# A pre-norm decoder layer on one core: four row operations moved from VectorE to GpSimd, row sums in one VectorE pass, all queues in a new order

## The chip, the cores and the metric

One core of one Trainium2 chip. The metric is the device time of one execution in microseconds, the median of several. The engines are TensorE (PE; PEld is its weight load), VectorE (DVE), ScalarE (ACT), GpSimd (POOL) and SyncE (SP, which here only issues DMAs). Each runs its own queue in the order in which the program lists it, and they meet at semaphores.

## The reference, cut to what matters

The input x is 32 sequences of 64 rows of 256 numbers, float32. Three sublayers follow, each added to x:

```python
x = x + attn(layernorm(x))                      # 16 heads of 16, causal, softmax over 64 keys
x = x + xattn(layernorm(x), ctx, mask)          # same heads on a context; scores clipped to +-50,
                                                # masked, softmax, output projection, times rs,
                                                # then a layernorm of that delta with gamma and beta
x = x + ffn(layernorm(x))                       # activations rounded to 8 bits a row, weights to
                                                # -1, 0, 1 times a scale; 256 -> 2 x 1024, silu(a)*b,
                                                # rounded again, 1024 -> 256
```

The row rounding is `round(x * 127 / max|x|)`, so it needs the largest magnitude of each row before the row can be rounded.

## The kernel before

The 2,048 rows are 16 tiles of 128 rows (two sequences each), numbered 0 to 15. All weights stay in SBUF. For every tile the program has some 85 steps, written as small functions `do_name(n)`: each waits for its inputs' semaphores, issues one instruction (on TensorE a group of matmuls) and raises a semaphore of its own. Below the functions each engine has one long written-out list of calls, which interleaves the steps of many tiles; that list is the engine's queue, and it alone sets the order. In TensorE's list there stand also bare waits, and `hold_clock(n, bank)` (L727), n matmuls of an identity whose result nobody reads. Which of the eight PSUM banks a step uses for a tile stands in the tables at the top (`XT_A`, `SC_A`, `UP_0` and so on).

Letters mark the sublayers: A the first attention, B the second, D the layernorm of its delta, C the feed-forward's norm. The steps that matter here, for one tile:

- A norm: VectorE takes `statsA`, `mvA` (mean and variance), GpSimd makes `vepsA` and `rstdA` = (variance + eps) to the power -0.5 (L292, L297), VectorE writes `xnA` = (x - mean) * rstd (L1065), and TensorE transposes it (`xn_t_A`). B is alike with `xnB` (L1112).
- First attention: TensorE writes scores for 16 heads into four PSUM banks, VectorE takes the row maximum `negmax` (L1070) and subtracts it in two halves `sub0`, `sub1`, ScalarE takes the exponential of each half into `probA` (128 rows x 16 heads x 64 keys). GpSimd then folds each half of the heads from 64 keys to 32 and from 32 to 16 (`fold32_0`, `fold16_0`, `fold32_1`, `fold16_1`, L302 to L317), VectorE sums the 16 that are left (`sumA`, L1087) and inverts the sum (`rsumA`), and GpSimd multiplies (`probN0`, `probN1`, L322 and L328). TensorE transposes the result, and ScalarE copies it out for the product with the values.
- `x1` = x + attention. GpSimd makes `x1b` = x1 + beta (L346) ahead of time for the end of the second attention.
- Second attention: scores, `expB` on ScalarE, `clip` on GpSimd (L350, 1,024 columns), product, `rsumB` and `onB` on VectorE, transposition, projection, then `yD`, `statsD`, `mvD`, `uD` on VectorE, `vepsD`, `rstdD` on GpSimd, and `x2` = uD * rstdD + x1b (L1151).
- Feed-forward: `statsC`, `mvC`, then `xcC` = x2 - mean (L1166) and its largest magnitude `amax` on VectorE, while GpSimd makes `vepsC` and `rstdC`. From both come small factors (`xclip`, `xrecip`, `sx`, `xmul`, `sx2`), and `xr` (tile `xrC`, L1202) rounds the row by adding a large constant. TensorE transposes and multiplies by the gate and up weights in two halves (`up0`, `up1`), ScalarE takes tanh, VectorE makes `u`, `h` and `hmax` for each half and five small factors, ScalarE rounds (`hr`, L588), TensorE transposes (`h_t`) and multiplies down (`down`), and VectorE adds x2 (`fin`, L1267).

Between the first tiles VectorE and ScalarE also sum, scale and round the feed-forward weights.

Of the kernel before, what the change touches and what calls it, by code (L numbers as in the profile page):

```python
# [70 lines left out]


def decoder_layer(nc, xs, ctxT, mask, wq1, wk1, wv1, wo1, wq2, wk2, wv2, wo2, vectors, wgu, wdn,
                  out):
    ctx = ExitStack()
    with ctx:
# [78 lines left out]
        def score_rows(banks):  # L155
# [20 lines left out]
            v1_done v1_00_ready v1_01_ready v1_10_ready v1_11_ready scores_done negmax_ready sub0_done  # L176
            sub1_done expA0_done expA1_done fold32_0_done fold16_0_done fold32_1_done fold16_1_done
            sumA_ready rsumA_ready probN0_ready probN1_ready p_t_0 p_t_1 pT0_ready pT1_ready pvA_done
            oTA_ready yA_done x1_ready statsB mvB vepsB rstdB xnB_ready xn_t_B xnT_B_ready q2_done
            qbd00_ready qbd01_ready qbd10_ready qbd11_ready k2_done kT0_ready kT1_ready v2_done v2_a_ready  # L180
            v2_b_ready stB_done expB_done clip_done pvB_done rsumB_ready onB_ready o_t_B oTB_ready yB_done
            yD_ready statsD mvD vepsD rstdD uD_ready x2_ready statsC mvC vepsC rstdC xcC_ready amax_ready
            xclip_ready xrecip_ready sx_ready xmul_ready sx2_ready xr_ready xq_t xqT_ready up0_done
            tanh0_done u0_done h0_done hmax0_done up1_done tanh1_done u1_done h1_done hmax1_done hs1_done
            hs2_done hs3_done hs4_done hr_done h_t hT_ready down_done fin_ready""".split()
        sems = {n: sem(n) for n in names}
        x_loaded = [sem(f"x_loaded_{k}") for k in range(6)]
# [1238 lines left out]
```

## Time and profile before

| | us |
|---|---|
| median of 3 runs | 299.45 (298.60 to 300.34) |
| the profiled execution | 298.17 |
| its span, first to last instruction | 296.4 |
| mean granted TensorE clock | 0.988 of full speed |

The span in 40 equal slices of 7.4 us, in tenths busy (9 is 90% or more), PEclk the granted clock in tenths:

```profile
PE   6899986999999999999999998999999999998835
DVE  2489996897999989596988998988898898999991
ACT  2376694869588986967787788787687777785543
POOL 7248779789665746555365473817465385611200
PEclk9999998999999999999999999999999999999998
```

Matmuls are pipelined and their ends are modelled, so a busy PE is not PE at its peak. A group of instructions has its busy time, the mean of one in ns, and the idle time of its engine just before them with what ended most of it. The chain of waits is followed back from the last instruction, at each step to what released it or to the instruction before it on its engine.

### The profile page before, as it was taken

The numbers are of one execution on the slowest core, as the hardware profiler recorded it, in microseconds if no ns is written. First come the engines' busy times: TensorE is split into PE (matmuls) and PEld (weight loads), VectorE is DVE, ScalarE is ACT, GpSimd is POOL, SyncE is SP. The second block draws the span as 40 slices with busy tenths as digits, with TensorE's granted clock in tenths as the row PEclk, the third lists the DMA queues.
The fourth block names the chain that finished last, engine by engine and source line by source line (L and its number), as shares of the span: only waits on it lengthen the run. The fifth ranks groups of instructions, "written<-read, shape, count | busy, mean of one in ns | idle before, by whom it ended". The sixth has DMA issues, their size and how long they took to land.

```text
span 296.4 us, 9353 instructions
## 1 busy us (share of the span) xinstructions
PE 272.2 (92%) x3727; PEld 216.9 (73%) x3744; DVE 251.6 (85%) x696; ACT 214.4 (72%) x469; POOL 164.7 (56%) x279
## 2 busy tenths in 40 slices
PE   6899986999999999999999998999999999998835
PEld 6787675787777777787786877786878768666524
DVE  2489996897999989596988998988898898999991
ACT  2376694869588986967787788787687777785543
POOL 7248779789665746555365473817465385611200
PEclk9999998999999999999999999999999999999998
DMA  6970100000100100020101010001010000000001
GB/s 223 404 314 22 39 20 0 20 20 2 38 21 2 54 20 22 17 56 18 39 2 35 4 38 2 20 20 38 2 37 2 25 15 3 18 3 20 18 20 35
DMA packets 8682, 12.66 MB, mean 43 GB/s; under 512 B 1088, under 2 KB 7232, under 8 KB 8384
## 3 DMA queue, kind: packets, MB, share of 16 engines
q1 hardware_dynamic: 7344, 10.10, 9.9%
q10 hardware_dynamic: 1296, 1.98, 1.9%
q8 instruction: 30, 0.49, 0.7%
q14 instruction: 12, 0.10, 0.1%
HBM read 9.97 MB, written 2.10 MB: 41 GB/s over the span
## 4 chain that ended last, share of the span: by engine, by line
PE 46%; DVE 31%; ACT 9%; issue 7%; POOL 6%; POOLq 0%; DVEq 0%
PE psum L669 12%; PE psum L675 11%; PE psum L681 7%; PE psum L715 4%; PE psum L723 3%; PE psum L697 3%; PE psum L729 3%; DVE negmax L1070 2%; DVE hmax L1232 2%; DVE wabs L1033 2%; ACT hr L588 2%; PE psum L707 2%; DVE hh L1222 2%; DVE hh L1207 1%; DVE x L1151 1%
## 5 line engine op out<-in xcount | busy, mean ns | idle before, releaser
L723 PE MATMUL psum<-wgu_q,xqT 128*128 128x512 bf16 x111 | 28.2, 379 | 2.5 <-issue 0.5
L588 ACT ACTIVATE hr<-hh,codedc,hsc 128x1024 f32<-128x1024 f32 x16 | 19.9, 1245 | 8.2 <-DVE hsc L1257 8.2
L350 POOL TENSOR_SCALAR probB<-expB,hi_all 128x1024 f32<-128x1024 f32 x16 | 18.9, 1181 | 10.6 <-ACT expB L562 10.5
L355 POOL TENSOR_SCALAR vepsD<-mvD 128x1 f32<-128x1 f32 x16 | 6.5, 406 | 29.3 <-DVE mvD L1138 29.1
L1070 DVE TENSOR_REDUCE negmax<-psum 128x16 f32<-128x1024 f32 x16 | 19.4, 1212 | 3.7 <-PE psum L697 3.6
L312 POOL TENSOR_TENSOR fold<-probA 128x256 f32<-128x256 f32 x16 | 11.8, 738 | 16.4 <-ACT probA L488 16.4
L715 PEld LDWEIGHTS psum<-vB,probB 128*64 128x64 f32 x512 | 16.5, 139 | 5.9 <-issue 4.2
L715 PE MATMUL psum<-vB,probB 128*64 128x34 f32 x512 | 18.3, 227 | 2.7 <-issue 2.5
L593 ACT ACTIVATE hT<-psum 128x1024 bf16<-128x1024 int16 x16 | 16.3, 1021 | 5.7 <-PE psum L681 5.6
L723 PEld LDWEIGHTS psum<-wgu_q,xqT 128*128 128x128 bf16 x128 | 11.4, 98 | 12.3 <-ACT xqT L573 0.9
L328 POOL TENSOR_TENSOR probN<-probA,rsumA 128x512 f32<-128x512 f32 x16 | 16.7, 1041 | 6.7 <-DVE rsumA L1092 6.5
L322 POOL TENSOR_TENSOR probN<-probA,rsumA 128x512 f32<-128x512 f32 x16 | 18.7, 1168 | 2.3 <-DVE rsumA L1092 2.3
L302 POOL TENSOR_TENSOR fold<-probA 128x256 f32<-128x256 f32 x16 | 11.9, 744 | 14.3 <-ACT probA L483 14.3
L681 PE MATMUL psum<-ident,probN 128*128 128x128 f32 x128 | 19.2, 277 | 0.3 <-POOL probN L322 0.2
L675 PE MATMUL psum<-xnTB,wq 128*128 128x128 f32 x128 | 19.1, 295 | 0.1
L669 PE MATMUL psum<-wdn_q,hT 128*128 128x256 bf16 x128 | 17.5, 282 | 1.6 <-ACT hT L593 1.6
L675 PEld LDWEIGHTS psum<-xnTB,wq 128*128 128x128 f32 x128 | 16.4, 200 | 2.6 <-issue 1.5
L675 PE MATMUL psum<-xnTA,wq 128*128 128x128 f32 x128 | 17.6, 281 | 0.6 <-ACT xnTA L441 0.6
L675 PE MATMUL psum<-ctx_sb,wk 128*128 128x128 f32 x128 | 17.6, 281 | 0.6 <-DVE hh L1227 0.5
L562 ACT ACTIVATE expB<-psum 128x1024 f32<-128x1024 f32 x16 | 16.4, 1023 | 1.8 <-PE psum L697 1.6
L669 PE MATMUL psum<-wv,ctx_sb 128*128 128x256 f32 x64 | 17.0, 388 | 0.5 <-ACT probT L498 0.5
L675 PEld LDWEIGHTS psum<-ctx_sb,wk 128*128 128x128 f32 x128 | 15.8, 191 | 2.2 <-DVE hh L1227 0.9
(156 smaller groups left out, 869.3 us busy)
## 6 DMA issues: line engine op xcount, KB each, us to landing
xin<-in_xs SPq DMA_DIRECT2D x16, 128.0 KB, 2.1
wgu_f<-in_wgu SPq DMA_DIRECT2D x1, 2048.0 KB, 13.8
out<-fin SPq DMA_DIRECT2D x16, 128.0 KB, 1.7
ctx_sb<-in_ctxT SPq DMA_DIRECT2D x13, 128.0 KB, 2.0
wdn_f<-in_wdn SPq DMA_DIRECT2D x1, 1024.0 KB, 15.5
vectors_sb<-in_vectors ACTq DMA_DIRECT2D x1, 514.5 KB, 7.9
wk<-in_wk SPq DMA_DIRECT2D x2, 256.0 KB, 5.4
wv<-in_wv ACTq DMA_DIRECT2D x2, 256.0 KB, 5.9
```

The source lines that it names most:

```text
L322: pool.tensor_tensor(probN(n)[:, 0:8], exp_rows(n)[:, 0:8], rsumA(n)[:, 0:8].unsqueeze(2).broadcast_to([P, H // 2, S]), ALU.mult)\
L328: pool.tensor_tensor(probN(n)[:, 8:16], exp_rows(n)[:, 8:16], rsumA(n)[:, 8:16].unsqueeze(2).broadcast_to([P, H // 2, S]), ALU.mult)\
L350: pool.tensor_scalar(probB(n)[:], expB(n)[:], hi_all[:, n:n + 1], E_LO, ALU.min, ALU.max)\
L562: act.activation(expB(n)[:], score_banks(SC_B[n]), ACT.Exp, scale=SCALE)\
L588: act.activation(hr(n)[:], hh(n)[:], ACT.Identity, bias=codedc[:], scale=hsc(n)[:, 2:3])\
L593: act.activation(hT(n)[:], bank_codes(H_T[n], F).rearrange("p (c t) -> p c t", c=FC), ACT.Copy, bias=-float(CODE))\
L669: last = pe.matmul(dst, x[:, c, :], w[:, c, :], start=(c == 0), stop=(c == n - 1))
L675: last = pe.matmul(dst[:, o * P:(o + 1) * P], w[:, c, o * P:(o + 1) * P], x[:, c, :], start=(c == 0), stop=(c == CC - 1))
L681: last = pe.transpose(dst[:, c * P:(c + 1) * P], src[:, c * P:(c + 1) * P], idt[:])
L715: last = pe.matmul(bank(k)[h * S:(h + 1) * S, n * VW:(n + 1) * VW], prob[:, n % PC, (n // PC) * P + h * S:(n // PC) * P + (h + 1) * S], v[ ...
L723: last = pe.matmul(bank(k), x[:, c, :], wgu_q[:, c, f0:f0 + HALF], start=(c == 0), stop=(c == CC - 1))
L1070: dve.tensor_reduce(negmax(n)[:].rearrange("p (r m) -> p r m", r=PC), score_rows(SC_A[n]), AX.X, ALU.max, negate=True)\
```

## The change

- `xnA`, `xnB`, `xcC` and `xr` become steps of GpSimd, with the same arithmetic, each one tensor_scalar of 128x256. GpSimd's order for a norm becomes veps, rstd, xn; for C it is mostly xcC, veps, rstd and later xr, for tile 15 vepsC, xcC, rstdC, xr.
- The four folds and their tiles go. `sumA` waits for both exponentials and reduces all of probA, 128x1024 to 128x16, in one VectorE instruction.
- `x1` of tile n waits for `x1b` of tile n - 4, whose input buffer it overwrites; `statsA` waits for `mvA` of two tiles before.
- Waits that another one covers are dropped (for `kbd0`, `v1_10`, `scores`, `stB`), and a few stand at another step.
- Every engine's list of calls is new, SyncE's too, and so are all bank tables. TensorE's list has 212 dummy matmuls in place of 150: the opening 64 as before, and 28, 15, 13, 46, 15, 16, 15 near the end in place of 10, 46, 15, 15. At the opening TensorE now takes v2(0) first, and k2(0), k2(1), v2(1) and the projections of tile 1 ahead of scores(0).

The core of the diff:

```diff
-        fold32, fold16 = ring("fold32", [P, H, 32]), ring("fold16", [P, H, 16])
...
-            def do_fold32_0(n):
-                pool.wait_ge(sems["expA0_done"], n + 1)
-                pool.tensor_tensor(fold32(n)[:, 0:8], exp_rows(n)[:, 0:8, 0:32], exp_rows(n)[:, 0:8, 32:64], ALU.add)\
-                    .then_inc(sems["fold32_0_done"], 1)
...
+            def do_xnA(n):
+                pool.wait_ge(sems["rstdA"], n + 1)
+                if n >= 2:
+                    pool.wait_ge(sems["xn_t_A"], n - 1)
+                pool.tensor_scalar(xnA(n)[:], xin(n)[:], mvA(n)[:, 0:1], rstdA(n)[:], ALU.subtract, ALU.mult)\
+                    .then_inc(sems["xnA_ready"], 1)
...
+            def do_xnB(n):
+                pool.wait_ge(sems["rstdB"], n + 1)
+                pool.tensor_scalar(xnB(n)[:], x1(n)[:], mvB(n)[:, 0:1], rstdB(n)[:], ALU.subtract, ALU.mult)\
+                    .then_inc(sems["xnB_ready"], 1)
...
+            def do_xcC(n):
+                pool.wait_ge(sems["mvC"], n + 1)
+                pool.tensor_scalar(xcC(n)[:], x2(n)[:], mvC(n)[:, 0:1], None, ALU.subtract)\
+                    .then_inc(sems["xcC_ready"], 1)
+
+            def do_xr(n):
+                pool.wait_ge(sems["xmul_ready"], n + 1)
+                pool.tensor_scalar(xrC(n)[:], xcC(n)[:], sx(n)[:, 1:2], CODED, ALU.mult, ALU.add)\
+                    .then_inc(sems["xr_ready"], 1)
...
             def do_sumA(n):
-                dve.wait_ge(sems["fold16_0_done"], n + 1)
-                dve.wait_ge(sems["fold16_1_done"], n + 1)
-                dve.tensor_reduce(sumA(n)[:], fold16(n)[:], AX.X, ALU.add)\
+                dve.wait_ge(sems["expA0_done"], n + 1)
+                dve.wait_ge(sems["expA1_done"], n + 1)
+                dve.tensor_reduce(sumA(n)[:], probA(n)[:].rearrange("p r (m k) -> p (r m) k", k=S), AX.X, ALU.add)\
                     .then_inc(sems["sumA_ready"], 1)
...
             def do_x1(n):
                 dve.wait_ge(sems["yA_done"], n + 1)
+                if n >= 4:
+                    dve.wait_ge(sems["x1b_ready"], n - 3)
```

VectorE's list from onB(15) to x2(15), before:

```python
do_onB(15); do_hmax0(13); do_u1(13); do_xcC(14); do_h1(13); do_amax(14); do_hmax1(13); do_fin(12); do_yD(15)
do_hs1(13); do_statsD(15); do_hs2(13); do_xclip(14); do_mvD(15); do_hs3(13); do_hd(13); do_uD(15)
do_hs4(13); do_xrecip(14); do_sx(14); do_xmul(14); do_sx2(14); do_xr(14); do_x2(15)
```

and after:

```python
do_onB(15); do_sx2(13); do_xmul(13); do_hk(13); do_h1(12); do_hmax0(12); do_hmax1(12); do_fin(11); do_hs1(12)
do_x2(14); do_hs2(12); do_yD(15); do_statsC(14); do_hs3(12); do_hd(12); do_mvC(14); do_hs4(12); do_statsD(15)
do_mvD(15); do_u1(13); do_amax(14); do_h1(13); do_xclip(14); do_hmax1(13); do_u0(13); do_xrecip(14); do_sx(14)
do_h0(13); do_xmul(14); do_sx2(14); do_hmax0(13); do_hk(14); do_hs1(13); do_uD(15); do_hs2(13); do_fin(12)
do_hd(13); do_x2(15)
```

## Rows read from the trace of the kernel before

**Rows 1.** The page's first part: busy us, share of the span, instructions.
```profile
PE 272.2 (92%) x3727; PEld 216.9 (73%) x3744; DVE 251.6 (85%) x696; ACT 214.4 (72%) x469; POOL 164.7 (56%) x279
```

**Rows 2.** The chain of waits: by engine; then by line, 50 to 100, 150 to 200.
```profile
PE 46%; DVE 31%; ACT 9%; issue 7%; POOL 6%; POOLq 0%; DVEq 0%
...
by line: PE psum L669 30.4%; PE psum L675 26.3%; PE psum L681 15.0%; PE psum L697 7.5%; PE psum L723 7.5%; PE psum L707 6.1%; PE psum L715 4.2%; PE psum L688 2.9%; issue 1.0%
...
by line: issue 9.8%; DVE negmax L1070 6.8%; PE psum L675 4.5%; POOL rstdD L360 3.6%; DVE hh L1222 3.6%; DVE x L1151 3.5%; PE psum L669 3.3%; POOL fold L302 2.9%; DVE hh L1227 2.8%; DVE hmax L1217 2.6%; DVE scA L1081 2.5%; PE psum L697 2.5%;
```

**Rows 3.** Windows: stretch and length in us, busy us (instructions) by engine, clock, DMA.
```profile
40.00:50.00 10.00, 6.87 (x100) 5.83 (x99) 7.37 (x15) 7.91 (x12) 9.76 (x11) 0.95 0.01 2
...
120.00:140.00 20.00, 18.79 (x274) 16.01 (x276) 14.59 (x42) 16.22 (x34) 11.25 (x19) 1.00 0.10 28
...
240.00:260.00 20.00, 19.61 (x289) 15.66 (x290) 17.87 (x61) 14.66 (x32) 11.99 (x19) 1.00 0.03 9
```

**Rows 4.** Groups of VectorE: busy us, mean ns, idle before and its releaser.
```profile
L1070 DVE TENSOR_REDUCE negmax<-psum 128x16 f32<-128x1024 f32 x16 | 19.4, 1212 | 3.7 <-PE psum L697 3.6
...
L1217 DVE TENSOR_REDUCE hmax<-hh 128x1 f32<-128x512 f32 x16 | 10.7, 667 | 0.0
...
L1065 DVE TENSOR_SCALAR xnA<-xin,mvA,rstdA 128x256 f32<-128x256 f32 x16 | 8.8, 551 | 3.4 <-POOL rstdA L297 3.3
L1166 DVE TENSOR_SCALAR xcC<-x,mvC 128x256 f32<-128x256 f32 x16 | 8.6, 537 | 0.2
L1112 DVE TENSOR_SCALAR xnB<-x,mvB,rstdB 128x256 f32<-128x256 f32 x16 | 8.4, 524 | 0.5 <-POOL rstdB L339 0.3
...
L1087 DVE TENSOR_REDUCE sumA<-fold 128x16 f32<-128x256 f32 x16 | 6.5, 408 | 2.0 <-POOL fold L317 1.9
...
L1202 DVE TENSOR_SCALAR xrC<-xcC,sx 128x256 f32<-128x256 f32 x16 | 6.0, 376 | 0.0
```

**Rows 5.** Groups of GpSimd, same columns.
```profile
L350 POOL TENSOR_SCALAR probB<-expB,hi_all 128x1024 f32<-128x1024 f32 x16 | 18.9, 1181 | 10.6 <-ACT expB L562 10.5
...
L302 POOL TENSOR_TENSOR fold<-probA 128x256 f32<-128x256 f32 x16 | 11.9, 744 | 14.3 <-ACT probA L483 14.3
L312 POOL TENSOR_TENSOR fold<-probA 128x256 f32<-128x256 f32 x16 | 11.8, 738 | 16.4 <-ACT probA L488 16.4
L346 POOL TENSOR_TENSOR x1b<-x,vectors_sb 128x256 f32<-128x256 f32 x16 | 11.8, 736 | 6.8 <-DVE x L1151 5.4 <-DVE x L1097 1.3
...
L307 POOL TENSOR_TENSOR fold<-fold 128x128 f32<-128x128 f32 x16 | 8.8, 548 | 1.1
L317 POOL TENSOR_TENSOR fold<-fold 128x128 f32<-128x128 f32 x16 | 7.7, 478 | 0.7
...
L365 POOL TENSOR_SCALAR vepsC<-mvC 128x1 f32<-128x1 f32 x16 | 4.0, 253 | 3.9 <-DVE mvC L1161 3.9
```

**Rows 6.** Timeline around 132 us: start us, us, instruction; VectorE's two, then GpSimd's two.
```profile
131.66 1.33 DVE L1151 SCALAR_TENSOR_TENSOR x<-uD,rstdD,x1b 128x256 f32<-128x256 f32 x1
...
133.90 1.24 DVE L1166 TENSOR_SCALAR xcC<-x,mvC 128x256 f32<-128x256 f32 x1
...
131.66 1.04 POOL L328 TENSOR_TENSOR probN<-probA,rsumA 128x512 f32<-128x512 f32 x1
...
133.88 1.11 POOL L350 TENSOR_SCALAR probB<-expB,hi_all 128x1024 f32<-128x1024 f32 x1
```

**Rows 7.** Timeline of VectorE at the end: onB, x2 and fin of tile 15.
```profile
269.84 0.41 DVE L1122 TENSOR_TENSOR onB<-psum,rsumB 128x256 f32<-128x256 f32 x1
...
276.38 0.48 DVE L1151 SCALAR_TENSOR_TENSOR x<-uD,rstdD,x1b 128x256 f32<-128x256 f32 x1
...
293.71 0.48 DVE L1267 SCALAR_TENSOR_TENSOR fin<-psum,hsc,x 128x256 f32<-128x256 f32 x1 [2.48 <-PE psum L669]
```

**Rows 8.** Windows near the end, columns as in rows 3.
```profile
284.00:287.00 3.00, 0.00 (x0) 0.00 (x0) 3.00 (x11) 1.24 (x1) 0.00 (x0) 1.00 0.00 0
...
289.00:291.00 2.00, 2.00 (x13) 1.51 (x12) 0.33 (x2) 1.24 (x1) 0.00 (x0) 0.50 0.00 0
```

More of the change, by code:

```diff
@@ L73, in decoder_layer @@
+H_T = (0, 6, 2, 1, 5, 7, 2, 7, 5, 7, 7, 5, 2, 6, 1, 2)
+DOWN = (4, 5, 2, 1, 6, 0, 6, 5, 3, 7, 7, 5, 2, 6, 1, 2)
+W_SUM = 0
+BV_T = 0
+BV_Y = 6
 def decoder_layer(nc, xs, ctxT, mask, wq1, wk1, wv1, wo1, wq2, wk2, wv2, wo2, vectors, wgu, wdn,
@@ L175, in decoder_layer @@
             statsA mvA vepsA rstdA xnA_ready xn_t_A xnT_A_ready k1_done qT_ready kbd0_ready kbd1_ready
[L176 to L185, printed above, removed]
+            v1_done v1_01_ready v1_10_ready v1_11_ready scores_done negmax_ready sub0_done sub1_done
+            expA0_done expA1_done sumA_ready rsumA_ready probN0_ready probN1_ready p_t_0 p_t_1 pT0_ready
+            pT1_ready pvA_done oTA_ready yA_done x1_ready statsB mvB vepsB rstdB x1b_ready xnB_ready xn_t_B
+            xnT_B_ready q2_done qbd00_ready qbd01_ready qbd10_ready qbd11_ready k2_done kT0_ready kT1_ready
+            v2_done v2_a_ready v2_b_ready stB_done expB_done clip_done pvB_done rsumB_ready onB_ready o_t_B
+            oTB_ready yB_done yD_ready statsD mvD vepsD rstdD uD_ready x2_ready statsC mvC vepsC rstdC
+            xcC_ready amax_ready xclip_ready xrecip_ready sx_ready xmul_ready sx2_ready xr_ready xq_t
+            xqT_ready up0_done tanh0_done u0_done h0_done hmax0_done up1_done tanh1_done u1_done h1_done
+            hmax1_done hs1_done hs2_done hs3_done hs4_done hr_done h_t hT_ready down_done fin_ready""".split()
         sems = {n: sem(n) for n in names}
@@ new lines, in _ @@
+            do_up0(13)
+            hold_clock(28, 7)
+            do_h_t(12)
+            hold_clock(15, 7)
+            do_down(12); do_xq_t(14)
+            hold_clock(13, 7)
+            pe.wait_ge(sems["fin_ready"], 13); do_up1(14); do_up0(14); do_h_t(13); do_xq_t(15); do_down(13)
+            pe.wait_ge(sems["h1_done"], 15); do_up0(15); do_up1(15)
+            hold_clock(46, 4)
+            pe.wait_ge(sems["h0_done"], 16); do_h_t(14)
+            hold_clock(15, 7)
+            do_down(14)
@@ L1059, in do_mvA @@
                     .then_inc(sems["mvA"], 1)
-            def do_xnA(n):
-                dve.wait_ge(sems["rstdA"], n + 1)
-                if n >= 2:
-                    dve.wait_ge(sems["xn_t_A"], n - 1)
-                dve.tensor_scalar(xnA(n)[:], xin(n)[:], mvA(n)[:, 0:1], rstdA(n)[:], ALU.subtract, ALU.mult)\
-                    .then_inc(sems["xnA_ready"], 1)
             def do_negmax(n):
@@ L1108, in do_mvB @@
                     .then_inc(sems["mvB"], 1)
-            def do_xnB(n):
-                dve.wait_ge(sems["rstdB"], n + 1)
-                dve.tensor_scalar(xnB(n)[:], x1(n)[:], mvB(n)[:, 0:1], rstdB(n)[:], ALU.subtract, ALU.mult)\
-                    .then_inc(sems["xnB_ready"], 1)
             def do_rsumB(n):
@@ L1162, in do_mvC @@
                     .then_inc(sems["mvC"], 1)
-            def do_xcC(n):
-                dve.wait_ge(sems["mvC"], n + 1)
-                dve.tensor_scalar(xcC(n)[:], x2(n)[:], mvC(n)[:, 0:1], None, ALU.subtract)\
-                    .then_inc(sems["xcC_ready"], 1)
             def do_amax(n):
@@ L1198, in do_sx2 @@
                     .then_inc(sems["sx2_ready"], 1)
-            def do_xr(n):
-                dve.wait_ge(sems["xmul_ready"], n + 1)
-                dve.tensor_scalar(xrC(n)[:], xcC(n)[:], sx(n)[:, 1:2], CODED, ALU.mult, ALU.add)\
-                    .then_inc(sems["xr_ready"], 1)
             def do_u0(n):
```

681 lines of the change are left out of this document (328 added, 353 removed).

## The prediction

> **What bounds the kernel now.** I read the page's first part, then its chain of waits, then the chain stretch by stretch, then the windows, and only then the groups of instructions. The first part is to show that two engines are close together: TensorE (PE) busy 272.2 us and VectorE (DVE) 251.6 us of a span of 296.4 us, with GpSimd (POOL) at 164.7 us, the least loaded [rows 1]. The profiled execution took 298.17 us, so 1.8 us lie around the span; it is 1.3 us under the median of the runs, 299.45 us.
>
> A busy share does not say which engine sets the end, so the chain comes next. Over the whole span PE has 46% of it, DVE 31%, ACT 9%, POOL 6% [rows 2]. By stretch it changes hands [rows 2]: from 50 to 100 us the chain is PE alone; from 150 to 200 us its largest lines are negmax, rstdD, h and x2 work, DVE and POOL, with single PE lines at 2.5 to 4.5%. So the kernel has stretches that only TensorE's own queue sets, where a lighter DVE is worth nothing, and stretches in which TensorE waits for results of DVE or POOL. The windows agree: from 240 to 260 us PE is busy 19.6 of 20 us, from 120 to 140 us 18.8, from 40 to 50 us (the weights are quantised there) only 6.9 of 10 [rows 3]. The end is a third regime, latency of one tile: from 284 to 287 us PE has no instruction at all [rows 8].
>
> **VectorE's work.** Four operations of 128x256 leave it: xnA 551 ns, xnB 524, xcC 537, xrC 376 [rows 4], together 1,988 ns a tile, 31.8 us over 16 tiles. One gets longer: sumA reduced 256 columns in 408 ns and now reduces the whole 1,024 of probA. No row has that form. From below stands the 512-column reduce of hmax, 667 ns; from above the 1,024-column negmax, which reads PSUM, 1,212 ns. The slope from 256 to 512 columns (259 ns) carried on gives 1,185 to 1,200, next to negmax, so I take 1,210: +0.80 us a tile, +12.8 us. Net VectorE: -31.8 + 12.8 = -19.0 us of busy time (bounds -27.7 with 667 ns, -19 with negmax). How much of it counts? The chain holds 31% of 296.4 us = 91.9 us of DVE's 251.6, that is 0.365 us of chain for each us of work [rows 1, 2]. -19.0 x 0.365 = **-6.9 us**. Bounds: nothing, if those waits only pass to PE, and -13 us if the stretches on which DVE decides shrink by twice its mean share.
>
> **GpSimd's work.** Four folds leave, 744 + 738 + 548 + 478 ns [rows 5], 2.51 us a tile, 40.2 us. Four tensor_scalar of 128x256 arrive. From below stands the one-column tensor_scalar vepsC, 253 ns; from above x1b, 256 columns with two inputs, 736 ns. The clip is the same kind of instruction with 1,024 columns, 1,181 ns; a quarter of the way from 253 to 1,181 is 485 ns, which I take. 64 x 0.485 = 31.0 us, so GpSimd gets 9.2 us lighter (bounds -24 and +6.9). It has 6% of the chain, 17.8 us for 164.7 us of work, 0.11 a us: **-1.0 us** (bounds -2.6 and +0.7).
>
> **The waits that move.** VectorE no longer stands at rstdA (3.4 us idle ahead of xnA [rows 4]); nearly all of that is at the start, where TensorE runs its opening dummy matmuls anyway, so I count nothing. x1 now also waits for x1b of four tiles before; x1b is three engine steps ahead in the queue of a tile long past, and I count nothing; if that cover were gone, x1, statsB and mvB of the newer tile and all of DVE's queue would stand behind one 736 ns x1b. The row sum starts after the second exp and no longer after a fold of each half (at least 744 + 548 ns behind the last exp, then 408); now 1,210 ns on one engine. That is shorter by 0.5 us for each tile and is already in the two sums. On the other side xnA, xnB, xcC and xr stand in GpSimd's queue behind probN (about 1.04 us each, two a tile [rows 6]) and the clip; who waits for them is the transposes, thus TensorE. Cost between 0 and 16 x 3 x half a 1.04 us operation = 25 us if nothing covers it; POOL is idle 44% of the span and the order interleaves, so I take it as contained in the next term.
>
> **The order.** Every engine's queue is written anew, and the masks of PSUM banks with it. This is the largest unknown. If all the time that PE stands free from 40 to 260 us at the rate of the window 120 to 140 (1.2 us in 20) went, the gain would be 13 us; loss side below. What I can work out is the end. Between onB(15) and x2(15) DVE's queue held 22 instructions, and x2(15) started 6.5 us after onB(15) [rows 7]. Now 36 stand between them, nine of 512 columns (0.67 us as hmax, less what neighbours overlap, 0.6), eight of 256 (0.4) and nineteen small ones (an estimate of 0.13 each): 11 us, 4 us more. That work is taken from earlier, so onB(15) should come earlier by as much when DVE paced the stretch before, and by nothing when PE did. I charge a third, **+1.5 us** (bounds -10, most of the 13, and +9, the 4 us whole and a fifth of the 25 us above). The opening changes too: v2(0), k2(0) and the projections of tile 1 now go through TensorE ahead of scores(0), so DVE's first negmax comes later; the same matmuls are due anyway, and the bounds hold it.
>
> **The last tile.** After x2(15): veps, then xcC, then rstd on one queue, where xcC lay beside them: +0.49 us. xr on GpSimd instead of DVE: 0.485 for 0.376 and one more hand-over of about 0.1: +0.2. Against it 46 dummy matmuls now fill TensorE's gap ahead of h_t(14). In the profile PE was empty from 284 to 287 us, and from 289 to 291 us the granted clock was 0.50, the lower level of 1.2 GHz, with down(14) and the start of h_t(15) in it [rows 8]. Those 2.0 us of matmuls would be 1.0 us at the upper level; about half of that stood ahead of h_t(15) on the path, the rest hid under hr(15) on ScalarE: **-0.5 us**. Together **+0.2 us**.
>
> **Sum.** 298.2 - 6.9 - 1.0 + 1.5 + 0.2 = 292.0 us for a profiled execution; the median stood 1.3 us above it, so **293 us**, 2.1% faster.
>
> **A shared port.** The timeline shows VectorE and GpSimd holding each other up: xcC at 133.90 took 1.24 us and ended with the clip that GpSimd had begun at 133.88; x2 at 131.66 took 1.33 us beside probN of the same start [rows 6]; the fourth moved operation, xrC, mostly alone, averages 376 ns, xcC 537. The Trainium skill, "SBUF — State Buffer", section "Who interferes with whom", says that a VectorE instruction in a two-port mode, or with two SBUF inputs against a reading GpSimd instruction, and the GpSimd instruction shut each other out for a whole instruction, whichever started first. Taken with rows: xnA, xnB and xcC stand 484 ns above three times xrC's 376 (1,612 - 1,128), 7.7 us over 16 tiles, and I read that excess as such waiting. My sum lets it vanish with the move. By the rule it can come back on uD and x2, which keep two SBUF inputs and now meet 64 new reading instructions of GpSimd in place of 64 folds; then VectorE gains 11.3 us instead of 19.0, 4.1 on the chain, and the time is 292.0 + 2.8 + 1.3 = 296 us.
>
> **Rivals.** (a) TensorE's queue decides everywhere, as it does from 50 to 100 us. For it: PE is at 92%, and its work is not lighter but longer by 62 dummies. Against: the chain of 150 to 200 us. VectorE's relief is then hidden: 299.5, give or take 1.2. Chance 0.13. (b) The port rule as above: 296. Chance 0.15, inside "faster". (c) Slower, by the tail: nothing is won in the middle (PE paces it), onB(15) ends at 270 us as now [rows 7], and the DVE work that the new order has left behind it adds 4.0 us, the last tile 0.7: 299.45 + 4.7 = 304. It decides as soon as onB(15) ends later than 265.5. For it: such a tail is latency, not rate. Against: DVE's queue up to onB(15) is lighter by nearly the whole 19 us and by those 4 us on top. Chance 0.24. (d) The change does more than its sum, because the order was badly fitted to real durations and the 1.2 in 20 us vanish too: about 285. Chance 0.10. That the change doesn't do what it says can't be: the instructions are moved in the code. (e) My forecast, 293, own range 290 to 297: 0.38.
>
> **How the numbers follow.** Faster by over 0.5% (below 297.95; 0.5% is about what a measurement can tell here): 0.38 + 0.15 + 0.10 less a little of each for the edge = 0.62. Within 0.5%: 0.13. Slower: 0.25. The range runs from 284 (d) to 304 (c), with 0.1 left out on either side.
>
> **What would show it.** Right: DVE near 233 us busy, sumA near 1.2 us, POOL near 155 us with the moved operations near 0.48, x2's mean still 0.6 or less, DVE's share of the chain below 25%, onB(15) done before 265.5 us. Wrong: uD and x2 longer than now (port); PE idle ahead of transposes with POOL named as releaser (GpSimd's queue); onB(15) near 270 (tail); PE alone in the chain and the time unchanged.

## The result

Slower: 306.56 us (median of four runs, 304.61 to 309.09) against 299.02 us for the kernel before in the same series. The ratio is 1.0253, with a 95% interval from 1.021 to 1.0296. The forecast was 293, with a range from 284 to 304. The profiled execution is the slowest of the four, 309.09 us, with a span of 307.1 us (before 296.4), 10.7 us more; the medians differ by 7.5. What is read from this trace is thus some 2.5 us larger than in a median execution.

The first part of the page of the kernel after (columns as in [rows 1]), and the first line of its chain of waits:

```profile
PE 277.1 (90%) x3788; PEld 223.2 (73%) x3806; DVE 238.9 (78%) x632; ACT 215.8 (70%) x469; POOL 184.6 (60%) x279
...
DVE 33%; PE 29%; POOL 25%; issue 7%; DMA 3%; ACT 2%; ACTq 0%; DVEq 0%; POOLq 0%
```

VectorE did get lighter, 251.6 to 238.9 us. But GpSimd, forecast at 155, went up from 164.7 to 184.6 us [rows 1], and its share of the chain from 6 to 25% [rows 2]. Its groups, after, say where that sits:

```profile
L336 POOL TENSOR_SCALAR xnB<-x,mvB,rstdB 128x256 f32<-128x256 f32 x16 | 22.0, 1378 | 0.9
L302 POOL TENSOR_SCALAR xnA<-xin,mvA,rstdA 128x256 f32<-128x256 f32 x16 | 20.4, 1277 | 3.4 <-PE psum L679 2.7
L366 POOL TENSOR_SCALAR xcC<-x,mvC 128x256 f32<-128x256 f32 x16 | 15.1, 941 | 4.5 <-DVE mvC L1160 4.4
L371 POOL TENSOR_SCALAR xrC<-xcC,sx 128x256 f32<-128x256 f32 x16 | 7.6, 478 | 15.9 <-DVE sx L1186 15.4
L341 POOL TENSOR_SCALAR probB<-expB,hi_all 128x1024 f32<-128x1024 f32 x16 | 17.9, 1121 | 19.8 <-ACT expB L559 19.8
```

Four instructions of the same kind and shape were forecast at 485 ns each. The one that multiplies and adds takes 478 ns; the one that subtracts alone 941; the two that subtract and multiply 1,277 and 1,378, more than the clip with four times the columns. Together they are 65.1 us where the sum had 31.0.

Who waits for them, from the list of waits of the kernel after (engine and line, what it waited for: us in total, times, longest):

```profile
PE psum L679 <- POOL xnB L336: 8.1, 10, 3.3
DVE amax L1165 <- POOL xcC L366: 5.8, 8, 1.3
PEld psum L679 <- POOL xnB L336: 5.1, 3, 3.7
DVE amax L1171 <- POOL rstdC L361: 4.9, 7, 1.8
```

TensorE's transposes of xnB stand still for GpSimd, 8.1 us where they waited 1.6 us for xnB on VectorE before, and VectorE stands still for the centring. The waits of PE and PEld can lie in the same gap and are not added up. The longest single wait is in the timeline of after near 48 us (start, length, instruction; in brackets idle time before it and its releaser):

```profile
44.55 1.39 DVE L1053 TENSOR_SCALAR wgu_q<-wgu_f 128x2048 bf16<-128x2048 f32 x1
44.83 1.87 POOL L324 TENSOR_TENSOR rstdB<-vepsB,nhalf 128x1 f32<-128x1 f32 x1
...
47.49 1.21 DVE L1053 TENSOR_SCALAR wgu_q<-wgu_f 128x2048 bf16<-128x2048 f32 x1
47.56 2.37 POOL L336 TENSOR_SCALAR xnB<-x,mvB,rstdB 128x256 f32<-128x256 f32 x1
...
49.98 0.69 PE L679 MATMUL psum<-ident,xnB 128*128 128x128 f32 x2 [3.32 <-POOL xnB L336]
```

The xnB that started at 47.56 beside a quantising pass of VectorE took 2.37 us instead of some 1.23, and TensorE had stood empty for 3.32 us when it came. Two windows of that place (columns as in [rows 3]):

```profile
48.00:52.00 4.00, 2.02 (x8) 1.93 (x9) 2.22 (x5) 1.10 (x3) 3.81 (x5) 0.60 0.10 33
50.00:55.00 5.00, 5.00 (x45) 3.83 (x46) 1.09 (x3) 3.81 (x5) 4.73 (x8) 0.50 0.00 0
```

So the gap is paid again: after it TensorE is busy for all 5 us at a granted clock of 0.50, its lower level of 1.2 GHz, and does 2.5 us worth of work. The kernel before has a dip there too, a shorter one:

```profile
50.00:55.00 5.00, 5.00 (x54) 4.18 (x53) 4.93 (x8) 2.83 (x9) 4.49 (x5) 0.76 0.00 0
```

In this window the lower clock costs the kernel after 1.3 us more than it cost before (5 us times 0.76 less 0.50).

The end, VectorE's onB, x2 and fin of tile 15 in after. The first row, onB(15), stood at 269.84 before [rows 7] and starts at 275.62 now; the other two:

```profile
286.95 0.48 DVE L1150 SCALAR_TENSOR_TENSOR x<-uD,rstdD,x1b 128x256 f32<-128x256 f32 x1
...
304.45 0.48 DVE L1256 SCALAR_TENSOR_TENSOR fin<-psum,hsc,x 128x256 f32<-128x256 f32 x1 [3.44 <-PE psum L667]
```

That splits the 10.7 us of span: 5.8 were lost up to onB(15), 4.8 between onB(15) and x2(15) (11.3 us against 6.5), and 0.2 from x2(15) to fin(15) (17.5 against 17.3).

### The profile page after: what moved, and what is told of

The parts are those of the page before. It is cut to its first block, busy times and chain, and to the rows that moved or that the text cites. A ratio compares the mean times of both kernels' runs of the same rounds, so it can differ in the third digit from the quotient of the medians.

```text
span 307.1 us, 9426 instructions
## 1 busy us (share of the span) xinstructions
PE 277.1 (90%) x3788; PEld 223.2 (73%) x3806; DVE 238.9 (78%) x632; ACT 215.8 (70%) x469; POOL 184.6 (60%) x279
## 4 chain that ended last, share of the span: by engine, by line
DVE 33%; PE 29%; POOL 25%; issue 7%; DMA 3%; ACT 2%; ACTq 0%; DVEq 0%; POOLq 0%
PE psum L667 9%; PE psum L673 8%; POOL xnB L336 5%; PE psum L679 5%; POOL xcC L366 3%; DVE negmax L1072 3%; PE psum L721 3%; DMA wv<-in_wv 3%; POOL rstdB L324 2%; PE psum L695 2%; DVE sumA L1089 2%; POOL probB L341 2%; DVE x L1150 2%; DVE hh L1216 2%; POOL probN L313 2%
## 5 line engine op out<-in xcount | busy, mean ns | idle before, releaser
L341 POOL TENSOR_SCALAR probB<-expB,hi_all 128x1024 f32<-128x1024 f32 x16 | 17.9, 1121 | 19.8 <-ACT expB L559 19.8
L336 POOL TENSOR_SCALAR xnB<-x,mvB,rstdB 128x256 f32<-128x256 f32 x16 | 22.0, 1378 | 0.9
L302 POOL TENSOR_SCALAR xnA<-xin,mvA,rstdA 128x256 f32<-128x256 f32 x16 | 20.4, 1277 | 3.4 <-PE psum L679 2.7
L313 POOL TENSOR_TENSOR probN<-probA,rsumA 128x512 f32<-128x512 f32 x16 | 16.9, 1055 | 8.9 <-DVE rsumA L1094 8.9
L679 PEld LDWEIGHTS psum<-ident,probN 128*128 128x128 f32 x128 | 14.8, 143 | 8.9 <-issue 2.7
L721 PEld LDWEIGHTS psum<-wgu_q,xqT 128*128 128x128 bf16 x128 | 12.4, 101 | 12.2 <-issue 2.1
L1089 DVE TENSOR_REDUCE sumA<-probA 128x16 f32<-128x1024 f32 x16 | 19.4, 1210 | 2.1 <-ACT probA L482 2.1
L307 POOL TENSOR_TENSOR probN<-probA,rsumA 128x512 f32<-128x512 f32 x16 | 16.9, 1059 | 5.9 <-DVE rsumA L1094 5.9
L331 POOL TENSOR_TENSOR x1b<-x,vectors_sb 128x256 f32<-128x256 f32 x16 | 11.7, 731 | 13.0 <-DVE x L1150 11.2
L667 PE MATMUL psum<-wo,oTB 128*128 128x256 f32 x64 | 18.5, 415 | 0.0
L667 PE MATMUL psum<-wv,xnTA 128*128 128x256 f32 x64 | 18.3, 410 | 0.0
## 6 DMA issues: line engine op xcount, KB each, us to landing
wgu_f<-in_wgu SPq DMA_DIRECT2D x1, 2048.0 KB, 13.4
```

The costliest lines, as they stand in the source:

```text
L302: pool.tensor_scalar(xnA(n)[:], xin(n)[:], mvA(n)[:, 0:1], rstdA(n)[:], ALU.subtract, ALU.mult)\
L313: pool.tensor_tensor(probN(n)[:, 8:16], exp_rows(n)[:, 8:16], rsumA(n)[:, 8:16].unsqueeze(2).broadcast_to([P, H // 2, S]), ALU.mult)\
L336: pool.tensor_scalar(xnB(n)[:], x1(n)[:], mvB(n)[:, 0:1], rstdB(n)[:], ALU.subtract, ALU.mult)\
L341: pool.tensor_scalar(probB(n)[:], expB(n)[:], hi_all[:, n:n + 1], E_LO, ALU.min, ALU.max)\
L667: last = pe.matmul(dst, x[:, c, :], w[:, c, :], start=(c == 0), stop=(c == n - 1))
L679: last = pe.transpose(dst[:, c * P:(c + 1) * P], src[:, c * P:(c + 1) * P], idt[:])
```

## The experiments

Times are medians in us. "Ratio" is to the kernel before on the same chip, with its 95% interval; a difference of two ratios is turned into time with 299 us.

**m_forms: what the form of the instruction costs.** To the kernel before, 52 tensor_scalar are appended on GpSimd behind the last tile, when nothing else runs; only their durations are read.

```diff
+            pool.wait_ge(sems["fin_ready"], NT)
+            for _ in range(4):
+                step(pool.tensor_scalar(out_m[:, 0:256], in_m[:, 0:256], mvA(0)[:, 0:1], mvA(1)[:, 0:1], ALU.subtract, ALU.mult))
...
```

> The kernel before, with 52 tensor_scalar instructions on GpSimd appended after the last tile, one after the other while all other engines are idle: thirteen forms, four times each, at 256 or 512 columns (P is a per-partition scalar from a tile). Theory F (the operation decides): GpSimd's subtract is slow, so at 256 columns 'subtract P, mult P' takes about 1.23 us and 'subtract P' alone about 0.94 us even with no other engine running, while 'add P, mult P', 'mult P, add P', 'mult P, add constant', 'min P, max constant' all take about 0.48 us. Rival Q (two per-partition scalars decide): 'add P, mult P' and 'mult P, add P' take 1.23 us too, and one scalar with nothing behind it 0.94. Rival R (VectorE holds GpSimd up at a shared port): alone, every form takes about 0.48 us.

Measured, GpSimd's groups of m_forms (busy us, mean ns):

```profile
L437 POOL TENSOR_SCALAR th<-hr,mvA 128x512 f32<-128x512 f32 x4 | 8.3, 2072 | 0.4
L441 POOL TENSOR_SCALAR th<-hr,mvA 128x512 f32<-128x512 f32 x4 | 6.2, 1560 | 0.4
L417 POOL TENSOR_SCALAR th<-hr,mvA 128x256 f32<-128x256 f32 x4 | 4.9, 1226 | 16.7 <-DVE fin L1296 16.4
L425 POOL TENSOR_SCALAR th<-hr,mvA 128x256 f32<-128x256 f32 x4 | 3.7, 927 | 0.4
L427 POOL TENSOR_SCALAR th<-hr,mvA 128x256 f32<-128x256 f32 x4 | 3.7, 923 | 0.4
L423 POOL TENSOR_SCALAR th<-hr,mvA 128x256 f32<-128x256 f32 x4 | 3.7, 922 | 0.4
L433 POOL TENSOR_SCALAR th<-hr 128x256 f32<-128x256 f32 x4 | 3.4, 848 | 0.3
L439 POOL TENSOR_SCALAR th<-hr,mvA 128x512 f32<-128x512 f32 x4 | 3.1, 767 | 0.4
L421 POOL TENSOR_SCALAR th<-hr,mvA 128x256 f32<-128x256 f32 x4 | 2.2, 554 | 0.4
L419 POOL TENSOR_SCALAR th<-hr,mvA 128x256 f32<-128x256 f32 x4 | 2.2, 554 | 0.4
L429 POOL TENSOR_SCALAR th<-hr,mvA 128x256 f32<-128x256 f32 x4 | 1.9, 478 | 0.4
L431 POOL TENSOR_SCALAR th<-hr,mvA 128x256 f32<-128x256 f32 x4 | 1.9, 473 | 0.4
```

| operations (operands) | ns at 256 columns | at 512 | ns a further column |
|---|---|---|---|
| subtract, mult (two per-row values) | 1,226 (L417) | 2,072 (L437) | 3.3 |
| add, mult, and mult, add (two per-row values) | 554 (L419, L421) | 767 (L439, mult, add) | 0.83 |
| subtract, add or mult alone (one per-row value) | 922 to 927 (L423 to L427) | 1,560 (L441, subtract) | 2.5 |
| subtract alone (a constant) | 848 (L433) | | |
| mult, add (per-row value, constant) | 478 (L429) | | |
| min, max (per-row value, constant) | 473 (L431) | | |

So it is the form, not a neighbour: the engine was alone here, and 1,226, 922 and 478 are the floors of xnA, xcC and xrC in the kernel. The one pair with a subtraction that was measured is slow. A single operation is slow whichever it is, as rival Q alone had said (its other half, that two per-row values make a pair slow, is ruled out by the 554 ns), so xcC gains nothing by becoming an addition, only by becoming a pair.

**a_add: the fast pair in place.** The kernel after with one word changed in three lines; its output differs from the reference's.

```diff
-                pool.tensor_scalar(xnB(n)[:], x1(n)[:], mvB(n)[:, 0:1], rstdB(n)[:], ALU.subtract, ALU.mult)\
+                pool.tensor_scalar(xnB(n)[:], x1(n)[:], mvB(n)[:, 0:1], rstdB(n)[:], ALU.add, ALU.mult)\
```

> The changed kernel with subtract replaced by add in xnA, xnB and xcC on GpSimd and nothing else changed; its output is not the reference's, since the mean is added where it should be taken off. Theory F: xnA and xnB fall from 1.28 and 1.38 us to about 0.5, xcC from 0.94 to 0.5, GpSimd loses some 34 us of busy time (185 to 151), the waits of TensorE for xnB go, and the kernel takes 292 to 298 us, that is 0.975 to 0.997 of the kernel before. Rival O (the new order and its tail decide): the durations may fall, the time stays at 303 to 307 us, ratio 1.015 to 1.025. Rival Q or R: durations stay and so does the time.

Measured: 294.94, ratio 0.9856 (0.9831 to 0.988). xnA 620 ns, xnB 610, xcC still 945; GpSimd 164.4 us busy. TensorE's waits for xnB fall from 8.1 to 3.1 us. One word in each of two norms is worth 11.9 us and turns the change from slower to 1.4% faster than before; the word in xcC changed nothing, where a fall to 0.5 us had been expected. The order, the row sum and the move itself are all in this kernel, so together they are a gain once the pair is a fast one.

**a_ma: the same arithmetic as a product and a sum, the extra terms made on GpSimd.** A one-column instruction ahead of each norm makes -mean * rstd, and one ahead of xcC makes -mean.

```diff
+            def do_nbB(n):
+                pool.wait_ge(sems["rstdB"], n + 1)
+                pool.tensor_scalar(nbB(n)[:], mvB(n)[:, 0:1], rstdB(n)[:], -1.0, ALU.mult, ALU.mult)\
...
-                pool.tensor_scalar(xnB(n)[:], x1(n)[:], mvB(n)[:, 0:1], rstdB(n)[:], ALU.subtract, ALU.mult)\
+                pool.tensor_scalar(xnB(n)[:], x1(n)[:], rstdB(n)[:], nbB(n)[:], ALU.mult, ALU.add)\
```

> The changed kernel with the same result by other operations: GpSimd makes nb = -mean*rstd in a one-column instruction and xn = x*rstd + nb (mult, add), and for the centring nb = -mean and x2 + nb. 48 one-column instructions more. Theory F: xnA and xnB about 0.5 us plus 0.22 to 0.3 for nb, GpSimd at about 165 us busy, time 294 to 300 us (0.98 to 1.00). Rival Q: mult and add with two per-partition scalars stay at 1.23 us, GpSimd grows, time 308 to 312. Rival O: 304 to 308.

Measured: 310.29, ratio 1.0377 (1.034 to 1.0414), the slowest of the variants of after, though xnB is down to 575 ns and GpSimd to 177.7 us busy. The 294 to 300 us expected from the form alone were missed; the time lies in the range given for rival Q, whose reason (two per-row values are slow) m_forms and xnB's 575 ns rule out. From GpSimd's groups and from its list of waits:

```profile
L382 POOL TENSOR_SCALAR xcC<-x,nbC 128x256 f32<-128x256 f32 x16 | 15.7, 980 | 1.5
L342 POOL TENSOR_SCALAR nbB<-mvB,rstdB 128x1 f32<-128x1 f32 x16 | 5.6, 353 | 1.4
L301 POOL TENSOR_SCALAR nbA<-mvA,rstdA 128x1 f32<-128x1 f32 x16 | 4.3, 266 | 1.3
L377 POOL TENSOR_SCALAR nbC<-mvC 128x1 f32<-128x1 f32 x16 | 3.9, 244 | 5.7 <-DVE mvC L1176 4.7
...
DVE amax L1181 <- POOL xcC L382: 10.2, 10, 1.7
PE psum L695 <- POOL xnB L347: 7.5, 6, 3.8
```

The 48 small instructions take 13.8 us, each between a statistic and the norm that TensorE waits for. Why they cost more than the slow form did is the question of n_pad below.

**a_neg: the same arithmetic, the means negated by VectorE.**

```diff
+            def do_nmB(n):
+                dve.wait_ge(sems["mvB"], n + 1)
+                dve.tensor_scalar(nmB(n)[:], mvB(n)[:, 0:1], -1.0, None, ALU.mult)\
...
-                pool.tensor_scalar(xnB(n)[:], x1(n)[:], mvB(n)[:, 0:1], rstdB(n)[:], ALU.subtract, ALU.mult)\
+                pool.tensor_scalar(xnB(n)[:], x1(n)[:], nmB(n)[:], rstdB(n)[:], ALU.add, ALU.mult)\
...
-                pool.tensor_scalar(xcC(n)[:], x2(n)[:], mvC(n)[:, 0:1], None, ALU.subtract)\
+                pool.tensor_scalar(xcC(n)[:], x2(n)[:], nmC(n)[:], 1.0, ALU.add, ALU.mult)\
```

> The changed kernel with the same result by fast forms: VectorE negates the three means (48 one-column instructions behind mvA, mvB, mvC, about 0.13 us each, 3 to 6 us of VectorE), GpSimd computes (x + (-mean)) * rstd with add, mult and centres with (x + (-mean)) * 1.0. Theory F (the form of the GpSimd instruction made the change slow): xnA and xnB near 0.6 us, xcC near 0.5 us where the variant with add alone had 0.94, GpSimd at 157 us or less, time 291 to 298 us, 0.975 to 0.995 of the kernel before. Rival S (this order is so tight that any instruction added anywhere costs its own length, as the 48 on GpSimd did): 299 us or more.

Measured: 295.31, ratio 0.9866 (0.9812 to 0.992), 1.3% faster than the kernel before, and faster than after. Its page's first part, four of its groups, its wait for xnB, the two windows shown of after, and x2 and fin of tile 15:

```profile
PE 272.1 (93%) x3806; PEld 218.9 (75%) x3806; DVE 243.8 (83%) x680; ACT 214.5 (73%) x469; POOL 157.2 (54%) x279
...
L339 POOL TENSOR_SCALAR xnB<-x,nmB,rstdB 128x256 f32<-128x256 f32 x16 | 10.9, 679 | 0.9
L304 POOL TENSOR_SCALAR xnA<-xin,nmA,rstdA 128x256 f32<-128x256 f32 x16 | 8.9, 556 | 3.6 <-PE psum L682 2.9
L369 POOL TENSOR_SCALAR xcC<-x,nmC 128x256 f32<-128x256 f32 x16 | 7.9, 491 | 6.3 <-DVE nmC L1178 5.2
L1124 DVE TENSOR_SCALAR nmB<-mvB 128x1 f32<-128x1 f32 x16 | 2.5, 154 | 0.6
...
PE psum L682 <- POOL xnB L339: 3.1, 2, 1.7
...
48.00:52.00 4.00, 3.52 (x44) 3.19 (x28) 3.77 (x9) 4.00 (x7) 3.73 (x5) 1.00 0.05 18
50.00:55.00 5.00, 3.19 (x32) 2.87 (x31) 1.91 (x3) 3.48 (x11) 4.92 (x8) 1.00 0.00 0
...
273.16 0.48 DVE L1163 SCALAR_TENSOR_TENSOR x<-uD,rstdD,x1b 128x256 f32<-128x256 f32 x1
...
290.33 0.48 DVE L1274 SCALAR_TENSOR_TENSOR fin<-psum,hsc,x 128x256 f32<-128x256 f32 x1 [3.43 <-PE psum L670]
```

48 instructions of 154 ns on VectorE buy 29.8 us of GpSimd's (57.5 to 27.7 us for the three groups). TensorE is fed near 48 us, so the clock stays up. That one gap is not the whole: in after the onB of tile 0 starts 4.7 us later than here, that of tile 8 7.4 and that of tile 15 13.4 us later (275.6 against 262.2), so most of the loss is gathered behind it, tile by tile. x2(15) comes 10.9 us behind onB(15), nearly as late as in after (11.3). The new order's longer tail is still there, and still the kernel is faster.

**n_A, n_B, n_C: which of the three it was.** a_neg's edit in one norm or the centring alone.

> The kernel after with the fast pair (VectorE negates the mean, GpSimd adds and multiplies) in the first norm xnA alone; xnB and xcC stay as they are. The fast pair in all three gave 295.3 us against 306.6 with none, a gap of about 11.5 us. Theory S (GpSimd's time as a sum: xnA is a third of what is saved, 16 x 0.65 = 10 of 26 us): about 302, ratio about 1.01. Theory M (the operation that TensorE waits for decides, and that is xnB: 21 us of waits against under 1 for xnA, which is made tiles ahead): 305 to 307, ratio 1.02 or more. Expected: Theory M, with a gain at the start at most, 304 to 307.

> The same with the fast pair in the second norm xnB alone. Theory S: 302, ratio 1.01. Theory M: most of the gap, 297 to 299, ratio below 1.0, TensorE's waits for xnB from 21 us to below 5. Expected: 298 to 301.

> The same with the fast pair in the centring xcC alone (here subtract alone, 941 ns, becomes add and mult by 1.0). Theory S: 16 x 0.35 = 5.6 of 26 us, so 304, ratio 1.017. Theory M: the centring delays the largest magnitude and the rounding, on which TensorE's last tile waits, so the tail alone gains, about 1 us: 305 to 306. The two are close here; the waits for xcC (5.8 us of VectorE's idle time) should go in both.

| | ratio (95%) | GpSimd's group, us | gain on after, us | us gained for each us | onB(15) |
|---|---|---|---|---|---|
| after | 1.0253 (1.021 to 1.0296) | | | | 275.6 |
| n_A, 305.33 us | 1.0206 (1.0163 to 1.025) | xnA 20.4 to 8.8 | 1.4 | 0.12 | 271.6 |
| n_B, 297.96 us | 0.9969 (0.9941 to 0.9998) | xnB 22.0 to 9.8 | 8.5 | 0.70 | 264.3 |
| n_C, 303.70 us | 1.0173 (1.014 to 1.0206) | xcC 15.1 to 7.8 | 2.4 | 0.33 | 270.8 |
| a_neg, 295.31 us | 0.9866 (0.9812 to 0.992) | all three 57.5 to 27.7 | 11.6 | 0.39 | 262.2 |

The gains are net of the 16 negations (2.5 us) that each variant adds to VectorE. The three add up to 12.3 us, near the 11.6 of all together. For the norms theory M held and theory S (each us of GpSimd counts the same, 302 us for either) did not: for nearly the same time of GpSimd xnB is worth several times xnA. The factor itself is loose, 8.5 us give or take 1.5 against 1.4 give or take 1.8 by the intervals, so xnA's gain may be nothing. The lists of waits say the same: of the 8.1 us that TensorE waits for xnB in after, 7.0 are left in n_A and 3.9 in n_B (the 21 us in the expectations are more than this list has). xnA is made tiles ahead of its use. For the centring theory M missed: n_C was expected at 305 to 306 from the tail alone and came out at 303.7, which is what theory S gave (304). n_B lies at the lower edge of what was expected of it (298 to 301).

**n_pad: the same small instructions, but behind.** a_neg with 48 one-column instructions more, whose results nobody reads.

```diff
+            def do_padB(n):
+                pool.tensor_scalar(padB(n)[:], nhalf[:], -1.0, None, ALU.mult)
...
-            do_rstdA(0); do_vepsA(1); do_xnA(0); do_rstdA(1); do_xnA(1); do_vepsA(2); do_rstdA(2); do_xnA(2)
+            do_rstdA(0); do_vepsA(1); do_xnA(0); do_padA(0); do_rstdA(1); do_xnA(1); do_padA(1); do_vepsA(2); do_rstdA(2); do_xnA(2); do_padA(2)
```

> The version with the fast pair in all three (295.3 us), with 48 one-column GpSimd instructions more, each right behind an xnA, xnB or xcC and read by nobody; the version where such instructions stood ahead of the norms and were waited for took 310.3. Theory Q (the instructions GpSimd issues are paid wherever they stand, since its queue sets the pace: 48 x 0.25 to 0.35 us = 12 to 17 us): 305 to 312, ratio 1.02 or more. Theory L (only what lies between the statistics and TensorE's transpose is paid): 295 to 299, ratio at most 1.0. Expected: between, nearer L, about 300.

Measured: 299.68, ratio 1.0039 (1.0009 to 1.007), where 300 was expected. The pads take 12.4 us (287, 258 and 230 ns each) and cost 5.2 us: 0.42 for each us, nobody waiting for them. In a_ma 13.8 us of the same kind of instruction stood ahead of the norm; against a_neg it is 15.3 us slower, of which its one-operation xcC explains 2.4 (the figure of n_C). The other 12.9 are 0.93 for each us, and VectorE even had 7.4 us less to do there. So GpSimd's queue is tight enough that even what nobody awaits costs. That a step between a statistic and the transpose costs about double is worked out from these two versions, which differ also in where the mean is negated; no run moved the same 48 instructions from behind to ahead.

**a_vec: the new order, the four operations back on VectorE,** at the times at which GpSimd began them.

```diff
-            def do_xnB(n):
-                pool.wait_ge(sems["rstdB"], n + 1)
-                pool.tensor_scalar(xnB(n)[:], x1(n)[:], mvB(n)[:, 0:1], rstdB(n)[:], ALU.subtract, ALU.mult)\
...
+            def do_xnB(n):
+                dve.wait_ge(sems["rstdB"], n + 1)
+                dve.tensor_scalar(xnB(n)[:], x1(n)[:], mvB(n)[:, 0:1], rstdB(n)[:], ALU.subtract, ALU.mult)\
...
```

> The changed kernel with xnA, xnB, xcC and xr back on VectorE, each set into VectorE's list where, by the trace of the changed kernel, GpSimd began it; everything else (order, one-pass row sum, dummy matmuls) as changed. VectorE gets 30 us of work back. Theory F: the placing on GpSimd cost more than VectorE's relief is worth, so 296 to 302 us (0.99 to 1.01). Rival O (the order is at fault): 308 to 314 us, since VectorE is loaded again and the order stays.

Measured: 307.27, ratio 1.0259 (1.0231 to 1.0288), the same as after and between the two ranges expected (296 to 302 if GpSimd's work is at fault, 308 to 314 if the order is). VectorE 256.6 us busy, GpSimd 123.6, the chain 52% VectorE. Against this kernel, taking four operations from VectorE, 25.0 us here, gave nothing in the slow form and 12.0 us in the fast one (a_add), 0.48 for each us. But this kernel is no clean measure of the order without the move, for its places were chosen from the trace of after. The xnB of tile 1 stands in VectorE's queue behind a quantising pass, and TensorE waits longer for it than for any xnB in after:

```profile
51.17 0.69 PE L657 MATMUL psum<-ident,xnB 128*128 128x128 f32 x2 [5.43 <-DVE xnB L1057]
```

Over the whole kernel TensorE waits 7.9 us for xnB, as in after, and from 50 to 55 us the granted clock is 0.50 here as well.

**b_sum: the kernel before with the row sum in one pass and nothing else.**

```diff
-            def do_fold32_0(n):
...
-                dve.tensor_reduce(sumA(n)[:], fold16(n)[:], AX.X, ALU.add)\
+                dve.tensor_reduce(sumA(n)[:], probA(n)[:].rearrange("p r (m k) -> p (r m) k", k=S), AX.X, ALU.add)\
```

> The kernel before with only the folds dropped and the row sum in one VectorE pass over 1,024 columns. VectorE +12.8 us, GpSimd -40 us. Where VectorE decides (0.365 of its time on the chain) that costs 4.7 us and the shorter way from exp to row sum gives part back: 299 to 304 us. Rival (the fold chain was what VectorE waited for): 294 to 298 us.

Measured: 307.60, ratio 1.0259 (1.0214 to 1.0305), above the 299 to 304 us expected: 7.7 us slower for the 12.8 us that VectorE's group sumA gained, 0.60 for each us, even with 40.2 us of folds gone from GpSimd. VectorE's share of the chain rises from 31 to 46%; GpSimd's stays at 6%, though a quarter of its work is gone. By itself, in an order made for the folds, this part of the change is a loss. a_vec has the same work on the same engines in the new order and the same ratio, 1.0259 (the intervals leave 1.6 us open). With the four operations in the places that a_vec gives them the new order buys nothing that shows; what it would be worth with better places was not tried.

**b_pool and b_pool_add: the kernel before, its order and its folds, with the four operations moved,** in the slow and in the fast pair (the output of the second differs from the reference's). TensorE also waits for VectorE's step ahead of the moved one, which the old order had covered.

```diff
+            def do_xnB(n):
+                pool.wait_ge(sems["rstdB"], n + 1)
+                pool.tensor_scalar(xnB(n)[:], x1(n)[:], mvB(n)[:, 0:1], rstdB(n)[:], ALU.subtract, ALU.mult)\
...
-            do_v1(1); do_xn_t_A(2)
+            do_v1(1); pe.wait_ge(sems["negmax_ready"], 1); do_xn_t_A(2)
...
```

> The kernel before with only the four operations moved to GpSimd (subtract as in the change), each set into GpSimd's list where VectorE began it in the trace; folds, row sum and order as before; TensorE's transposes of the moved tiles also wait for the VectorE step that stood ahead of each. Theory F: GpSimd gets 16 x (1.23 + 1.23 + 0.93 + 0.48) = 62 us more and reaches some 225 us busy; time 308 to 320 us. Rival O (the order of the change is what cost): 295 to 302 us.

> The kernel before with only the four operations moved to GpSimd and subtract replaced by add, so that its output is not the reference's. Theory F: xnA and xnB near 0.6 us, GpSimd near 207 us; the time falls by 6 to 14 us against the same kernel with subtract, to 297 to 306 us. Rival O: no difference between the two, both near 300.

Measured: 329.41 (ratio 1.0989, 1.0936 to 1.1041) and 311.07 (1.0377, 1.0331 to 1.0423). Both are slower than expected (308 to 320 and 297 to 306). GpSimd is busy 223.7 and 202.3 us, with 42% and 36% of the chain. The slow pair costs 18.3 us here for 21.4 us of busy time, 0.86 a us, where it costs 0.59 in after (11.9 for 20.2). With the folds beside it even the fast pair loses 3.8% against the kernel before, and without them, in the new order, it wins 1.4% (a_add). That the folds had to go for the move to pay, and that the row sum's loss is the price of room on GpSimd, is the likeliest reading. It is argued and not shown, since the two kernels differ in their order as well, and no run had the move without the folds in the old order.

## Why the prediction failed

The runs split the change into steps, from one kernel to the next. The first and the last step are one edit each. The two between hang on the places that a_vec chose; only their sum, -12.0 us from b_sum to a_add against a forecast of -6.5, is free of them.

| step | kernels | us | forecast |
|---|---|---|---|
| row sum in one pass, folds gone | before, b_sum | +7.7 | +4.7 VectorE, -4.4 GpSimd |
| new order | b_sum, a_vec | 0.0 | +1.5 and +0.2 |
| four operations moved, fast pair in both norms | a_vec, a_add | -12.0 | -11.6 VectorE, +3.4 GpSimd |
| subtraction in the norms | a_add, after | +11.9 | 0 |
| together | | +7.6 | -6.2 |

- **GpSimd's work: the step that failed.** The prediction wrote "a quarter of the way from 253 to 1,181 is 485 ns, which I take", for all four. That was right for xrC alone (478). The mean of the four is 1,018 ns. The bound from above, 736 ns, was wrong with it: three of the four lie above, since every row used was a form with another pair of operations (the clip takes a minimum and a maximum: 473 ns at 256 columns in m_forms) or another count of inputs. The line through the clip measured the fast pairs and was carried to the slow ones.
- **What a microsecond of GpSimd costs.** The chain's share, 0.11 a us, was the second error of this step. With the true work, +24.9 us in the groups instead of -9.2, it would have given +2.7 us in place of -1.0 and a forecast near 297, still faster. Measured were 0.39 on the mean, 0.42 for pads that nobody awaits and 0.70 for xnB. The share belonged to a queue that had only folds, norm factors, probN, x1b and the clip in it; the moved steps put GpSimd on the path, 6 to 25% of it. Most of these two errors shows as the 11.9 us of the last step, the larger part of the 13.6 by which the forecast missed.
- **VectorE's work.** The groups came out as summed: -19.1 us against -19.0, sumA at 1,210 ns as forecast. The busy time fell by only 12.7 us, because it counts a moment in which two neighbouring instructions overlap once: all groups together fall from 295.8 to 276.7 us, the 19.1, and stand above the busy 251.6 and 238.9. The factor of 0.365 was low for the row sum, where 0.60 was measured, and the -4.4 us for the folds that leave GpSimd were not seen in b_sum. This step was forecast at +0.3 and measured at +7.7. Order and move were forecast at -6.5 and measured at -12.0. The two misses, 7.4 and 5.5 us, point opposite ways and leave 1.9 us: that they nearly cancel is luck.
- **The waits that move.** Named rightly (the transposes wait for xnB behind GpSimd's queue), bounded by 25 us, and then put at nothing beyond the order's 1.5. This is where the miss was paid: TensorE waits 1.6 us for xnB before, 8.1 in after and 3.1 in a_neg.
- **The order, the end and the last tile.** onB(15) to x2(15): +4 us forecast, +4.8 measured. x2(15) to fin(15): +0.2 forecast, +0.2 measured.
- **The rivals.** (c), 304 us, came nearest. Its point of decision, onB(15) at 265.5 us, holds over all versions with after's order: at 262.1 and 262.2 a_add and a_neg are faster, at 264.3 and 265.8 n_B and n_pad are within 0.5%, at 270.8 to 275.6 n_C, n_A, a_vec, after and a_ma are slower. Its reason does not hold: TensorE does not pace the middle, since onB(15) moved by 13.4 us with three instructions of GpSimd. (a) falls with it. (d) didn't come.
- **A shared port, (b).** uD did lengthen, 487 to 605 ns, x2 hardly, 631 to 640. But in a_vec, where none of the four is on GpSimd, uD takes 590 ns, so the moved instructions are not what lengthened most of it (in the old order, in b_pool, they take it to 526). The excess that the prediction read off the four operations is no fixed part of them: on VectorE they take 454, 416, 350 and 340 ns in a_vec, 1,560 together against 1,988 before. The folds are the smaller part of that, since in b_sum, without folds and in the old order, the four take 1,870; which neighbours make the rest stayed open. The price of sharing showed on the other engine: the xnB that began at 47.56 ended 1.23 us, its usual length, after the quantising pass had ended at 48.70, and beside another such pass at 54.16 xnB took 2.38 us. That agrees with the Trainium skill, "SBUF — State Buffer", section "Who interferes with whom": a VectorE instruction in a two-port mode and a GpSimd instruction shut each other out for a whole one.

The Trainium skill, "GPSIMD Engine Reference", section "4.1 Engine selection", calls GpSimd roughly at line rate for one input. The runs agree roughly for the fast pair (553 ns for xnA in n_A; on VectorE 551 before and 454 in a_vec) and not for the form this kernel uses (1,277): there the measurement decides.

## What to carry to other kernels

Before an operation moves to another engine, time that very form there: the pair of operations and the kinds of operands, not only the instruction and its shape; a bound drawn from other forms is no bound. Here `(x + (-mean)) * rstd` costs GpSimd less than half of `(x - mean) * rstd`, and a negation of one column on the engine with room decides whether the move pays. Price a moved step by who waits for it, not by its new engine's share of the chain: the same 12 us were worth 8.5 us in the norm that TensorE waits for and 1.4, or nothing, in the one that is made ahead.
